# Expert weights gathered from the f32 inputs instead of from bf16 copies in DRAM

### Which function is being tuned?

```python
# per batch element: modulation, gated linear attention, then a mixture of 8 experts
x = x + ga * attention(layernorm(x) * (1 + ca) + sa)
h = layernorm(x) * (1 + cb) + sb
probs = softmax(h @ router_w.T); top_v, top_i = top_k(probs, 2)     # two experts per token
gate = zeros((N, 8)).at[arange(N)[:, None], top_i].set(top_v / sum(top_v))
for e in range(8):                                  # w1r: 1024 x 8 x 2048, w2r: 8 x 2048 x 1024, f32
    out = out + gate[:, e:e+1] * (gelu(h @ w1r[:, e, :]) @ w2r[e])
x = x + gb * out
```

### Which lines change?

The two bf16 copies in DRAM and the 96 converting DMAs are gone, with the wait for them. The gathers take their rows from the f32 inputs, now for all eight experts' rows (hence the new bound and the index without the offset of one expert), and convert on the way into SBUF: each gather reads 2 MB and writes 1 MB.

```diff
-    w1b_d = nc.dram_tensor("w1b", [6144, 2048], BF16).ap()
-    w2b_d = nc.dram_tensor("w2b", [6144, 2048], BF16).ap()
-    w1g_d = w1b_d.rearrange("(r c) n -> r (c n)", c=2)
-    w2g_d = w2b_d.rearrange("(r c) n -> r (c n)", c=2)
+    w1g_d = w1_d.rearrange("(r c) n -> r (c n)", c=2)
+    w2g_d = w2_d.rearrange("(r c) n -> r (c n)", c=2)
...
-                def precast(n0, n1):
-                    for n in range(n0, n1):
-                        m = 8 + n // 2
-                        src, dst = (w1_d, w1b_d) if n % 2 == 0 else (w2_d, w2b_d)
-                        g.dma_start(out=dst[(m - 8) * 128:(m - 7) * 128, :].rearrange("(a b) n -> b a n", b=16),
-                                    in_=src[m * 128:(m + 1) * 128, :].rearrange("(a b) n -> b a n", b=16)
-                                    ).then_inc(d_pre, 16)
...
-                precast(0, 5)
                 for i in range(1, 15):
...
-                    precast(5 + (i - 1) * 7, min(5 + i * 7, 2 * NPRE))
...
-                weights_end = g.to_reg(3071)
+                weights_end = g.to_reg(4095)
...
-                g.wait_ge(d_pre, 16 * 2 * NPRE)
...
-                ve.tensor_scalar(out=wof, in0=es, scalar1=512.0, scalar2=float(BIG - 512),
+                ve.tensor_scalar(out=wof, in0=es, scalar1=512.0, scalar2=float(BIG),
```

More of the change, by code:

```diff
@@ L30 @@
 NDUMP = 256
-NPRE = 48
 NLEAD = 3
@@ L236, in build_program @@
         d_rt = sem("d_rt")
-        d_pre = sem("d_pre")
         d_sc = [sem("d_sc%d" % j) for j in range(4)]
```

### What does the profiler show before the change?

How to read it: one execution, slowest core, us unless ns; L and a number is a source line. 1 busy time by engine, 2 the same in 40 slices (tenths; PEclk the granted TensorE clock), 3 DMA queues, 4 the chain that set the end, 5 groups by cost and what they waited for, 6 DMA issues and landing times.

```text
span 1492.8 us, 23593 instructions; the slowest of 8 cores (1453.0 to 1492.8 us)
## 1 busy us (share of the span) xinstructions
PE 1259.8 (84%) x7555; PEld 614.4 (41%) x7555; DVE 664.3 (45%) x1724; ACT 436.9 (29%) x865; POOL 563.3 (38%) x614
## 2 busy tenths in 40 slices
PE   1347899989999999998830778999999999999996
PEld 0114444444444444444410333444444444445443
DVE  0113557667677676666660322233333333323331
ACT  1114545555555555554400111111111111111110
POOL 5000131022222222221320455666666666666652
PEclk9976899999999999999965899999999999999999
DMA  9999999999999999999998595686478428822742
GB/s 164 167 175 163 179 118 133 132 125 128 127 122 134 132 127 136 134 128 119 134 179 150 92 159 87 156 267 176 91 221 257 74 38 273 276 37 37 229 83 43
DMA packets 84342, 212.63 MB, mean 142 GB/s; under 512 B 41436, under 2 KB 41820, under 8 KB 75008
## 3 DMA queue, kind: packets, MB, share of 16 engines
q0 software_dynamic: 78464, 192.86, 76.9%
q1 hardware_dynamic: 5760, 18.26, 4.2%
HBM read 522.74 MB, written 88.67 MB: 410 GB/s over the span
## 4 chain that ended last, share of the span: by engine, by line
PE 70%; DVE 8%; DMA 8%; issue 6%; another core or an unknown queue 3%; ACT 2%; POOL 1%; DVEq 1%; ACTq 0%; POOLq 0%
PE R L864 18%; PE R L605 16%; PE SA L890 8%; PE SB L890 8%; PE R L612 6%; PE T L579 4%; DMA xrows<-rowl,posi 3%; DMA wo<-wmod 2%; PE O L579 2%; DMA y<-yb,sidx 2%; DMA rg<-xrows,gidx 1%; DVE U L1116 1%; DVE sg L1123 1%; PE O L562 1%
## 5 line engine op out<-in xcount | busy, mean ns | idle before, releaser
L1069 ACT ACTIVATE he<-R 128x512 bf16<-128x512 f32 x156 | 90.6, 597 | 600.6 <-PE R L864 316.3
L422 POOL DMA_INDIRECT xrows<-row,posi x28 | 28.7, 1024 | 371.4 <-DVE posi L1238 333.6
L864 PE MATMUL R<-wqk,hT 128*128 128x512 bf16 x640 | 158.5, 389 | 12.1 <-issue 7.3
L1134 DVE TENSOR_SCALAR hT<-T,modc 128x128 bf16<-128x128 bf16 x440 | 115.8, 335 | 117.5 <-PE T L579 93.3
L864 PE MATMUL R<-wg,hT 128*128 128x512 bf16 x608 | 149.4, 387 | 5.4 <-issue 5.3
L605 PE MATMUL R<-wqk,hT 128*128 128x512 bf16 x512 | 122.1, 394 | 17.3 <-DMA wqk<-WqkT 17.3
L605 PE MATMUL R<-wv,hT 128*128 128x512 bf16 x512 | 120.6, 384 | 18.0 <-DMA wv<-WvT 14.8
L1503 DVE SCALAR_TENSOR_TENSOR yb<-SA,gate,gbc 128x512 f32<-128x512 f32 x39 | 29.3, 751 | 238.3 <-PE SB L890 147.9
L890 PE MATMUL SA<-wv,heT 128*128 128x512 bf16 x320 | 123.2, 385 | 5.2 <-DMA wv<-w2b,widx 5.2
L890 PE MATMUL SB<-wv,heT 128*128 128x512 bf16 x320 | 123.0, 384 | 0.0
L1496 DVE COPY heT<-O 128x1024 bf16<-128x1024 bf16 x78 | 53.0, 689 | 148.0 <-remote 93.4
(11 more groups left out here) (233 smaller groups left out, 1934.3 us busy)
## 6 DMA issues: line engine op xcount, KB each, us to landing
w1b<-w1t POOLq DMA_DIRECT2D x48, 512.0 KB
w2b<-w2t POOLq DMA_DIRECT2D x48, 512.0 KB
xb<-x SPq DMA_DIRECT2D x16, 512.0 KB, 15.3
y<-xb SPq DMA_DIRECT2D x16, 512.0 KB, 14.3
wo<-wmod POOLq DMA_DIRECT2D x8, 768.0 KB, 74.2
wo<-wmod POOLq DMA_DIRECT2D x8, 512.0 KB, 20.7
wqk<-WqkT POOLq DMA_DIRECT2D x8, 512.0 KB, 43.2
wv<-WvT POOLq DMA_DIRECT2D x8, 512.0 KB, 64.2
```

The source lines that it names most:

```text
L422: g.indirect_dma_start(out=rows_d, out_offset=bass.IndirectOffsetOnAxis(posi[:, k:k + 1], 0), in_=(row[c % 3] if c < 14 else rowl[c - 14]) ...
L864: mm = pe.matmul(R[(4 * s + j) % 3], hT2[s % 2][:, k * 128:(k + 1) * 128], w1q[q][:, w0:w0 + 512], start=(k == 0), stop=(k == 7))
L1069: act.activation(out=he[s % 2][:, j * 512:(j + 1) * 512], in_=R[(4 * s + j) % 3], func=AF.Gelu).then_inc(a_he, 1)
L1134: mm = ve.tensor_scalar(out=dst[:, k * 128:(k + 1) * 128], in0=src[:, k * 128:(k + 1) * 128], scalar1=col(c_scale, k), scalar2=col(c_bias, ...
```

### How long did it take before?

| what | value |
|---|---|
| median of 3 executions | 1493.8 us (1482.82 to 1497.57) |
| profiled execution | 1494.37 us, span of its slowest core 1492.8 us |
| spans of the other cores | 1453.0 to 1474.5 us |
| TensorE busy (matmul) | 1259.8 us, 84% |
| VectorE, ScalarE, GpSimd busy | 664.3, 436.9, 563.3 us |
| DMA moved | 212.63 MB, mean 142 GB/s |
| HBM read, written | 522.74 MB, 88.67 MB |

### What happened to the run time?

Change in run time: +5.5%.

| | before | changed |
|---|---|---|
| median of 4 executions | 1488.31 us | 1571.85 us |
| ratio, 95% interval | | 1.055 [1.0474, 1.0626] |
| spans of the cores, profiled execution | 1453.0 to 1492.8 us | 1540.6 to 1569.9 us |
| first expert matmul, mean of the cores | 827.3 us | 796.4 us |
| from there to the end, mean of the cores | 637.8 us | 760.5 us |

So the slots start 31 us earlier and take 123 us longer.

The account below looks back on a forecast made before the run. Attention was taken as bound by TensorE, the expert part as held up by DMA gathers at expert changes. A gain of 45 to 55 us against 60 to 120 lost, net 10 to 70 lost, gave 1522 us, range 1460 to 1582.

Parts of the forecast that it names:

- a gain of about 50: Attention and its end: dropping the conversions inside DRAM gives back 45 to 55 us.
- a loss of about 78: Expert part: stalls of TensorE at expert changes, put at 60 to 120 us in all.
- attention has little to gain: Attention: TensorE is 96% busy, so a free DMA saves only 5 to 15 us.
- the last modulation weights and row scatters would land within a few microseconds: End of attention: without conversions in the queue, TensorE's 42.9 us wait mostly goes, giving back about 40 us.
- 42 to 52 us of DMA for one expert from f32: Expert part: 52 us at 162 GB/s, or 42 if reads alone limit; a bf16 gather about 21.
- two changes close together stall TensorE 28 to 48 us: Expert part: a close pair needs 84 to 104 us plus 20, against 76 us for both queues.
- a lone change: Expert part: needs 42 to 52 us plus 15, against about 60 us, and just fits.
- the changes come as three pairs and a single: Expert part: two close pairs, plus 3 to 23 us for the wider one, lose 60 to 120 us.
- The net: Whole kernel: gain less loss leaves 10 to 70 us lost, nearer the lower half.

### Why the prediction had the direction and not the size

The main cause of the measured 83 us, 5.5%, is that a change of expert now keeps the DMA full for about 50 us, where it took about 30 with bf16 copies, and that it comes in the part of the kernel where TensorE depends on it. With the gathers from f32 alone, and the conversions still made, the kernel took 1628.16 us against 1491.35; with the conversions dropped alone, and bf16 gathers kept, 1457.45. The expert part grew from 637.8 us to 760.5 in the mean of the cores, and what stands ahead of it shrank by 31. The forecast of 28 us was a gain of about 50 less a loss of about 78; both terms were mis-sized, the loss by more.

- *Forecast: attention has little to gain, 5 to 15 us, though the DMA was full all through it.* Right: the last matmul of attention starts 7 us earlier in the mean of the cores. Between 300 and 650 us core 7 was busy 338.1 us on TensorE with the DMA at a share of 0.11, and 334.9 with it at 1.01, so the full queue held TensorE up by little.
- *Forecast: at the seam between attention and the slots the last modulation weights and row scatters would land within a few microseconds, so 40 us come back, 45 to 55 in all.* Too high. The slots start 31 us earlier, 7 of it from attention and 24 at the seam, and with the conversions dropped alone the whole gain was 34 us. The conversions were not the only thing in the queue: the first experts' own 8 MB, loaded from f32, are issued there too, and from 720 to 780 us the DMA still shows a share of 1.01 to 1.03. The wait for the modulation weights fell from 43.3 to 13.4 us on core 7, and the last row scatter still took 18.8 us to land (43.9 before).
- *Forecast: 42 to 52 us of DMA for one expert from f32, 21 from bf16.* Right at its upper end: two changes, 18.1 MB with the rows among them, filled the DMA for 100 us at 181 GB/s written. Against a stretch of 60 us for two with bf16, that is 50 us per change instead of 30.
- *Forecast: two changes close together stall TensorE 28 to 48 us.* Right for the stall itself: on core 7 the two such stretches left it idle for 44.6 and 39.7 us of 100. What a stall costs besides was left out: the granted clock fell to its lower level (0.52 in 20 us without a matmul), and in the expert part as a whole the same matmuls took 25 us longer, beside 97 us more of idle time.
- *Forecast: a lone change needs 42 to 52 us plus 15 for rows and results, about as long as the 60 us from its first free quarter to the last needed one, and just fits.* This step failed. (57 to 67 us against 60 fits only at its lower end.) With queue B kept on one expert, only three lone changes were left; the kernel took 1505.48 us, and its expert part 676.6 us against 636.1 with bf16 gathers and no conversions: 40 us, 13 each. Part of it is order: in one queue, 1 MB gathers hold up the rows of the next slots, wanted three slots after their issue, and the results, each of which must land before GpSimd issues the next (in the changed kernel GpSimd waited 154.4 us for them on core 7, up to 37.1 at a time). But with the rows also fetched seven slots ahead, about 34 of the 45 us by which the lone changes raise the mean of the cores' spans stayed, on a single execution, and TensorE waited for the weights themselves. Whether the transfer was longer or the window shorter than counted is not shown.
- *Forecast: the changes come as three pairs and a single, so 60 to 120 us are lost.* Seven changes cost 123 us. The forecast left out, besides the lone ones, a change on the tail: when queue A has run out, queue B alone has little to hide a load behind. On core 7 the time from queue A's last first product to the end grew from 61.2 to 87.5 us, and by 23 us in the mean of the cores. The rows of the forecast were those of core 1, the one core on which this time did not grow (57.9 and 58.1 us).
- *The net, 10 to 70 us lost, 28 taken as the likeliest.* Measured: 83. The likeliest value was taken near the lower end, and both terms were off the same way: the gain, 31 to 34 us, 11 to 24 too high, the loss, 123 us, just over its upper bound. The direction came out for the reason that was given.

What TensorE is seen waiting for was not where the remedy lay. Of its waits on core 7, 116.1 us were for the rows of a slot and 30.1 for weights; with the rows gathered seven slots ahead the waits for rows fell to 11.4 us, those for weights rose to 93.6, and the kernel took 1560.39 us, about 10 us less and hardly clear of the noise. The queue was as full in those stretches (a DMA share of 1.02 where it had been 1.00), so the wait mostly changed its name.

The Trainium skill, page "DMA: Bandwidth & Descriptors", section "SWDGE vs HWDGE vs iDMA", says that a DMA which casts or accumulates can only be issued from GpSimd's software path, and that this path has one queue. The trace agrees: 142.52 of the 162.28 MB run in one software queue, converting gathers, row gathers and accumulating results together. The Trainium skill, page "HBM Reference", section "Specifications (TRN2)", gives each core about 358 GB/s when both cores of a pair stream. The trace does not settle whether that share is the limit: 181 GB/s written in the crowded stretch is at most 362 read, by an estimate that doubles every byte as converted, but single 20 us stretches reached 215 written (at most 430 read by the same estimate), and bf16 gathers 398 before. Both are above the page's figure, and the measurement decides. No run here parts the bytes read from the conversion itself, so which of the two makes an f32 change cost 50 us stays open.

### What carries over to other kernels?

Work in a full queue costs little as long as nothing urgent stands behind it: converting once, during a stage that is bound by TensorE, was cheap (34 us, about 8 in that stage and the rest at its end), and reading twice the bytes later, on demand, cost about 134. When a prefetch gets longer, count its window for everything in the same queue, not for its own data alone, and count the last load, which has little other work to hide behind (23 us here). Add to a stall what it costs after it: here the matmuls lost 25 us beside 97 us of idle time. A wait for a small transfer in a full queue is the wait for the large ones ahead of it; moving the small one forward moves the name of the wait more than its length.

### What was not expected?

The page's count of bytes read from HBM rose from 522.74 to 732.45 MB though the kernel moves fewer bytes; it stayed at exactly 732.45 MB when queue B's four changes were left out, which moved 33.5 MB less. So it counts gathers whose indices are out of range as if they were read; the rise fits this, 1.05 MB more for each of the 296 gathers issued, real or not, less 1.05 MB for each of the 96 conversions. Those gathers do leave packets in the queue: with 32 real ones turned into skipped ones the packets under 512 B on core 7 rose from 39,902 to 43,998, by 4,096, so a skipped gather shows as 128 small packets. What they cost in time is not measured.
